# An FFN's elementwise products split otherwise between VectorE and GpSimd, chunk by chunk

## The chip, the cores and the metric

The kernel runs on one core of one Trainium2 chip. The metric is the device time of one execution in microseconds (us); three executions of the kernel before gave 1126.25, 1128.04 and 1131.81, with a median of 1128.04. Times of the profile come from one further execution, taken by the hardware profiler. The engines are named as the profile names them: PE (TensorE, matmuls), DVE (VectorE), ACT (ScalarE), POOL (GpSimd), SP (SyncE, which issues the transfers of the tiles).

## The reference, cut to what matters

A transformer block works on 4096 tokens of width 512 (128 sequences of 32 tokens). A quantized linear layer, layer norm, attention with rotary embedding and an output projection give x1; a router with low-rank experts gives x2; then comes the FFN, the part that the change is about:

```
q, s   = quant(rmsnorm(x2) * w)                # int8 values and a scale per token
gate   = (q @ Wgq.T) * s * wsg                 # 1376 columns
up     = (q @ Wuq.T) * s * wsu                 # 1376 columns
h      = silu(gate) * up
q2, s2 = quant(h)                              # needs max |h| over all 1376 columns
out    = x1 + (q2 @ Wdq.T) * s2 * wsd
```

silu(g) is computed as g * (tanh(g / 2) + 1) / 2. So per element of h there are a scaling of the gate product, a scaling of the up product by wsu, a tanh, the sum tanh + 1, two multiplications and the maximum of absolute values. The token's scale and the factor 1/2 are put into scalars per token.

## The kernel before, in words

The 4096 tokens are 32 tiles of 128 tokens, one token per partition. Four slots (0 to 3) work on one tile each, so eight tiles pass through every slot. A slot owns two PSUM banks B[0] and B[1] of 512 fp32 columns, an area in SBUF and buffers of its own. A setup of about 116 us (weights rounded, transposed, and their scales spread to all partitions) comes first.

A tile's work is cut into 32 stages (STAGES, L39): cond and norm, the attention, x1_T, router and gates, lora, rms, z_T, then the FFN: gate_up0 to gate_up2, hidden0 to hidden2, h_round, h_T, down, out. The 1376 columns of the FFN are three chunks of 512, 512 and 352 columns (FCH, L37), which is what the digits 0 to 2 stand for.

The order of the work is written out by hand. TURNS (L207) is a string of 128 digits; each digit is a slot, which then does its next stage. ENTER (L209) gives the stage with which each slot begins the string, so a slot that begins in the middle finishes one tile and starts the next within the string. ORDER lists slot, stage and a tile offset for each turn, and rounds (L215) runs it: once for the start, once in full, six times as a loop, and a last part for the end. Every engine walks through this same list and does its part of each stage, in this order, waiting on semaphores for the parts of the others. One full pass is called a round here; it does four tiles' worth of work. An engine never takes a later turn's work ahead of an earlier one, so a wait holds all that is queued behind it on that engine.

For chunk n of a slot, the engines do this in the kernel before:

- gate_up n, PE (L1005 to L1013): four matmuls with w_gate into B[0], four with w_up into B[1]. From the second chunk on, each half waits for DVE to have emptied its bank (gu_sc).
- gate_up n, DVE: hid_g = B[0] * gate_s (L828), then hid_u = B[1] * up_s (L830). ACT: hid_t = tanh(hid_g * scale) (L526).
- hidden n, DVE: hid_t = (hid_t + 1) * hid_g (L833), all in SBUF; POOL: hid_u = hid_u * hid_t (L387), which is h up to a scalar. In the stage after it, DVE takes the chunk's maximum of absolute values (L837).
- h_round: DVE makes the scales from the three maxima in tiny operations (L840 to L849), ACT rounds all 1376 columns (L529). h_T: PE transposes (L1020). down: PE (L1028), then DVE's product L852. out: POOL adds x1 (L390), SP stores the tile.

SP's queue is in the same order of turns: the store of a slot's tile waits for POOL's L390, and the load of xT for some slot's next cond (L310) is queued behind it. POOL's operands all lie in SBUF.

Other lines that the prediction speaks of: PE's first matmuls of a tile (cond, L924); PE's transpose of the gated low-rank product (hg_T, L997), which waits for the last of the small DVE operations of router and gates (L780 to L805, L796 and L803 among them); PE's matmuls of pv (L970); DVE's norm product, which reads a bank (L718).

Of the kernel before, what the change touches and what calls it, by code (L numbers as in the profile page):

```python
# [5 lines left out]
def adaln_attn_ffn_kernel(nc, d):  # L6
# [34 lines left out]
              "gate_up0", "gate_up1", "gate_up2", "hidden0", "hidden1", "hidden2", "h_round", "h_T", "down", "out")  # L41

    ctx = ExitStack()
    with ctx:
# [123 lines left out]
        def phase(name, *ns):  # L168
            group, out, before = sems(name), [], 0
            for n in ns:  # L170
# [25 lines left out]
        gu_sc, gu_h = phase("gate_up_dve", 6, 3)  # L196
        h_step = phase("h_step", 10)
# [3 lines left out]
        hid_ok, out_ok = phase("ffn_pool", 3, 1)  # L201
# [5 lines left out]
        TURNS = ("2112301231202031203103021301131223120210320130323012031201323120"  # L207
                 "2132231002332132302123211023031023110301230311203210300130302010")
        ENTER = (15, 9, 1, 7)  # L209
# [115 lines left out]
        def _(pool):  # L325
# [32 lines left out]
            def stage(s, k, it):  # L358
# [25 lines left out]
                for n, (lo, hi) in enumerate(FCH):  # L384
                    if k == f"hidden{n}":
                        pool.wait_ge(gu_h.sem[s], gu_h.done(it, n + 1) if n < 2 else gu_h.phase_done(it))
                        nc.gpsimd.tensor_tensor(hid_u[s][:, lo:hi], hid_u[s][:, lo:hi], hid_t[s][:, lo:hi], ALU.mult).then_inc(hid_ok.sem[s], 1)  # L387
# [8 lines left out]
        def _(act):  # L396
# [64 lines left out]
            def stage(s, k, it):  # L461
# [65 lines left out]
                if k == "h_round":  # L527
                    act.wait_ge(h_step.sem[s], h_step.done(it, 9))
# [16 lines left out]
        def _(dve):  # L545
# [160 lines left out]
            def stage(s, k, it):  # L706
# [118 lines left out]
                for n, (lo, hi) in enumerate(FCH):  # L825
                    if k == f"gate_up{n}":
                        dve.wait_ge(gu_mm.sem[s], gu_mm.done(it, 2 * n + 1))
                        V.tensor_tensor(hid_g[s][:, lo:hi], B[0][:, 0:hi - lo], gate_s[:, lo:hi], ALU.mult).then_inc(gu_sc.sem[s], 1)  # L828
                        dve.wait_ge(gu_mm.sem[s], gu_mm.done(it, 2 * n + 2) if n < 2 else gu_mm.phase_done(it))
                        V.tensor_tensor(hid_u[s][:, lo:hi], B[1][:, 0:hi - lo], up_s[:, lo:hi], ALU.mult).then_inc(gu_sc.sem[s], 1)  # L830
                    if k == f"hidden{n}":
                        dve.wait_ge(gu_tanh.sem[s], gu_tanh.done(it, n + 1))
                        V.scalar_tensor_tensor(hid_t[s][:, lo:hi], hid_t[s][:, lo:hi], 1.0, hid_g[s][:, lo:hi],  # L833
                                               ALU.add, ALU.mult).then_inc(gu_h.sem[s], gu_h.full if n == 2 else 1)
                    if k == f"hidden{n + 1}" or n == 2 and k == "h_round":
                        dve.wait_ge(hid_ok.sem[s], hid_ok.done(it, n + 1))
# [273 lines left out]
```

## Time and profile before

| | us |
|---|---|
| median of three executions | 1128.04 |
| lowest, highest | 1126.25, 1131.81 |
| profiled execution, first to last instruction (span) | 1129.8 |
| PE busy in it | 949.8 (84%) |
| DVE busy | 898.6 (80%) |
| ACT busy | 530.0 (47%) |
| POOL busy | 396.9 (35%) |

The profiled execution's own time is known by its span alone, 1129.8 us, which lies within the three executions. The busy shares are means over the setup, in which PE is mostly idle, and the rounds; the groups of rows below look into one round. A busy PE is one with a matmul in flight. "Waits" name the instruction that came last before an engine went on; the chain follows, from the last instruction backwards, what released each step.

### The profile page before, as it was taken

To read this page: it belongs to the slowest core of one execution; us is meant where nothing else is said; L and a number is where in the kernel's file an instruction comes from. 1 tells how busy PE (TensorE), PEld (TensorE's weight loads), DVE (VectorE), ACT (ScalarE), POOL (GpSimd) and SP (SyncE) were. 2 spreads that over 40 slices of the span, in tenths; PEclk is the share of its full clock that TensorE was granted. 3 is DMA by queue.
4 is the path that set the end of the run, shared out by engine and by line. 5 is a ranking of instruction groups with operands and counts; after the bars stand their busy time and mean duration, and the time that the engine had idled before them with its cause. 6 is when DMAs were issued, how large, how long until landed. Compare 5 with 4: busy or idle time off the path is not lost.

```text
span 1129.8 us, 16847 instructions
## 1 busy us (share of the span) xinstructions
PE 949.8 (84%) x5741; PEld 550.0 (49%) x5741; DVE 898.6 (80%) x2267; ACT 530.0 (47%) x1001; POOL 396.9 (35%) x354
## 2 busy tenths in 40 slices
PE   4125798989898989989898989889898989898995
PEld 1023365545554555445554555445554555445642
DVE  4975687888787877887788877887888878888784
ACT  2065155444454445444454445445554445444543
POOL 2033232245223532345234532344324432354233
PEclk9655999999999999999999999999999999999999
DMA  8044000020000100020000200010001100020000
GB/s 301 19 147 172 0 1 2 1 84 28 1 1 29 67 19 0 0 84 28 0 0 29 83 1 0 28 56 29 0 0 65 47 1 0 28 71 13 1 10 28
DMA packets 20363, 41.72 MB, mean 37 GB/s; under 512 B 2720, under 2 KB 3264, under 8 KB 19792
## 3 DMA queue, kind: packets, MB, share of 16 engines
q1 hardware_dynamic: 19968, 40.21, 10.3%
q0 software_dynamic: 336, 0.88, 0.3%
q8 instruction: 18, 0.29, 0.1%
q14 instruction: 41, 0.34, 0.1%
HBM read 32.69 MB, written 8.39 MB: 36 GB/s over the span
## 4 chain that ended last, share of the span: by engine, by line
PE 38%; DVE 37%; issue 9%; ACT 6%; DMA 5%; POOL 4%; SPq 1%; DVEq 0%; POOLq 0%; ACTq 0%
PE bank L1011 6%; PE bank L924 6%; PE bank L915 5%; DMA xT<-in_x_T 3%; PE bank L1000 3%; PE bank L949 3%; PE bank L994 2%; PE bank L983 2%; PE bank L1028 2%; DVE small L796 2%; DVE area L830 2%; DVE area L833 2%; DVE small L837 2%; PE bank L970 2%; PE bank L957 2%
## 5 line engine op out<-in xcount | busy, mean ns | idle before, releaser
L387 POOL TENSOR_TENSOR area<-area 128x512 f32<-128x512 f32 (+1 forms) x96 | 114.4, 1192 | 251.4 <-DVE area L833 251.4
L924 PE MATMUL bank<-w_eff,xT 128*128 128x512 f32 x256 | 119.1, 610 | 14.3 <-DMA xT<-in_x_T 13.4
L994 PE MATMUL bank<-w_c,area 128*128 128x512 f32 x256 | 115.1, 592 | 0.0
L526 ACT ACTIVATE area<-area,small 128x512 f32<-128x512 f32 (+1 forms) x96 | 64.6, 673 | 87.2 <-DVE area L828 87.2
L1011 PE MATMUL bank<-w_gate,work_bf 128*128 128x512 bf16 (+1 forms) x384 | 90.0, 357 | 13.7 <-DVE area L828 13.1
L364 POOL TENSOR_TENSOR area<-area 128x640 f32<-128x640 f32 x32 | 49.4, 1545 | 137.0 <-DVE area L741 137.0
L1011 PE MATMUL bank<-w_up,work_bf 128*128 128x512 bf16 (+1 forms) x384 | 90.0, 357 | 0.0
L915 PE MATMUL bank<-consts,area 128*128 128x128 f32 x512 | 74.9, 280 | 12.4 <-ACT area L485 11.8
L1028 PE MATMUL bank<-w_down,area 128*128 128x512 bf16 (+1 forms) x352 | 82.2, 382 | 0.0
L924 PEld LDWEIGHTS bank<-w_eff,xT 128*128 128x128 f32 x256 | 47.2, 194 | 70.2 <-issue 48.1
L915 PEld LDWEIGHTS bank<-consts,area 128*128 128x128 f32 x512 | 59.7, 144 | 24.7 <-ACT area L485 21.9
L828 DVE TENSOR_TENSOR area<-bank,gate_s 128x512 f32<-128x512 f32 (+1 forms) x96 | 60.3, 628 | 13.3 <-PE bank L1011 11.8
L380 POOL TENSOR_TENSOR x<-x,xt 128x512 f32<-128x512 f32 x32 | 40.7, 1271 | 84.0 <-issue 84.0
L994 PEld LDWEIGHTS bank<-w_c,area 128*128 128x128 f32 x256 | 46.3, 190 | 45.9 <-issue 45.9
L367 POOL TENSOR_TENSOR area<-area,consts 128x1024 f32<-128x1024 f32 x32 | 61.1, 1909 | 20.6 <-ACT area L475 20.6
L915 PEld LDWEIGHTS bank<-consts,work 128*128 128x128 f32 x384 | 45.4, 141 | 47.1 <-issue 25.8
L833 DVE SCALAR_TENSOR_TENSOR area<-area 128x512 f32<-128x512 f32 (+1 forms) x96 | 66.0, 688 | 0.0
L1020 PE MATMUL bank<-consts,area 128*128 128x128 f32 (+1 forms) x352 | 51.9, 282 | 16.3 <-ACT area L536 11.1
L915 PE MATMUL bank<-consts,work 128*128 128x128 f32 x384 | 59.5, 277 | 6.2 <-ACT work L466 5.2
L830 DVE TENSOR_TENSOR area<-bank,up_s 128x512 f32<-128x512 f32 (+1 forms) x96 | 60.4, 629 | 4.6 <-PE bank L1011 4.1
L949 PE MATMUL bank<-area 128*32 128x256 f32 x1024 | 61.9, 382 | 1.2 <-POOL area L367 1.2
L1011 PEld LDWEIGHTS bank<-w_gate,work_bf 128*128 128x128 bf16 x384 | 36.6, 100 | 53.7 <-issue 34.0
(194 smaller groups left out, 2080.0 us busy)
## 6 DMA issues: line engine op xcount, KB each, us to landing
xT<-in_x_T SPq DMA_DIRECT2D x32, 256.0 KB, 2.7
xt<-in_x_tok SPq DMA_DIRECT2D x32, 256.0 KB, 3.0
out<-work SPq DMA_DIRECT2D x32, 256.0 KB, 2.0
area<-in_ffn_wd SPq DMA_DIRECT2D x4, 688.0 KB, 6.7
area<-in_ffn_wg SPq DMA_DIRECT2D x10, 256.0 KB, 2.7
area<-in_ffn_wu SPq DMA_DIRECT2D x10, 256.0 KB, 2.9
area<-in_w_qkv SPq DMA_DIRECT2D x1, 1536.0 KB, 15.5
consts<-in_consts SPq DMA_DIRECT2D x1, 1034.0 KB, 5.5
```

The costliest lines, as they stand in the source:

```text
L367: nc.gpsimd.tensor_tensor(k_bd[s].rearrange("p (b g q) -> p b g q", b=NB, g=G), k_T[s].rearrange("p (b q) -> p b q", b=NB).unsqueeze(2).to ...
L387: nc.gpsimd.tensor_tensor(hid_u[s][:, lo:hi], hid_u[s][:, lo:hi], hid_t[s][:, lo:hi], ALU.mult).then_inc(hid_ok.sem[s], 1)
L526: A(hid_t[s][:, lo:hi], hid_g[s][:, lo:hi], ACT.Tanh, scale=deq[s][:, 1:2]).then_inc(gu_tanh.sem[s], 1)
L828: V.tensor_tensor(hid_g[s][:, lo:hi], B[0][:, 0:hi - lo], gate_s[:, lo:hi], ALU.mult).then_inc(gu_sc.sem[s], 1)
L830: V.tensor_tensor(hid_u[s][:, lo:hi], B[1][:, 0:hi - lo], up_s[:, lo:hi], ALU.mult).then_inc(gu_sc.sem[s], 1)
L833: V.scalar_tensor_tensor(hid_t[s][:, lo:hi], hid_t[s][:, lo:hi], 1.0, hid_g[s][:, lo:hi], ALU.add, ALU.mult).then_inc(gu_h.sem[s], gu_h.fu ...
L915: last = TR(dst[:, i * P:(i + 1) * P], src[:, i * P:(i + 1) * P], idn)
L924: last = MM(B[0][:, :], xT[s][:, c, :], w_eff[:, c, :], start=c == 0, stop=c == KC - 1)
L949: last = MM(dst[b * SEQ:(b + 1) * SEQ, :], q_T[s][:, q0:q0 + SEQ], k_bd[s][:, b * 256:(b + 1) * 256], start=True, stop=True, tile_position ...
L994: MM(B[0][:, :], x1T[s][:, c, :], w_c2[:, c, 0:D], start=c == 0, stop=False)
L1011: last = MM(B[j][:, 0:hi - lo], work_bf[s][:, c, :], wt[:, c, lo:hi], start=c == 0, stop=c == KC - 1)
L1028: last = MM(B[1][:, :], hid_bf[s][0:n, f, :], w_down[0:n, f, :], start=f == 0, stop=f == FC - 1)
```

## The change

Three of the FFN's elementwise operations per chunk become differently shared. DVE no longer multiplies the up bank by up_s. It forms (tanh + 1) * B[1] with the up product straight from its bank. POOL makes hid_g * up_s in gate_up n, and multiplies the two in hidden n. The result is the same product of four factors. The up bank is now emptied by DVE's operation in hidden n, after the tanh.

The stages change places: gate_up0, hidden0, gate_up1, hidden1, gate_up2, hidden2, so a chunk passes both stages before the next chunk begins. DVE takes the maximum of chunks 0 and 1 in one reduction over 1024 columns (in hidden2, after that chunk's product), and that of chunk 2 in h_round. The counts of the semaphores follow (hid_ok 6 instead of 3 per tile, h_step 9 instead of 10, gu_h is gone). PE's code is untouched: its up half of chunk n + 1 waits for the same count of gu_sc, which now stands for DVE's operation in hidden n.

TURNS and ENTER are new as a whole. A round now begins with slot 0's out, and slots 3, 1 and 2 in gate_up1, gate_up2 and z_T.

```diff
@@ -38,7 +38,7 @@
 
     STAGES = ("cond", "norm", "norm_round", "y_T", "qkv", "rope", "qk_T", "scores", "softmax", "softmax_sum",
               "p_T", "pv", "att", "att_T", "o", "x1_T", "router", "gates", "hg_T", "lora", "rms", "z_T",
-              "gate_up0", "gate_up1", "gate_up2", "hidden0", "hidden1", "hidden2", "h_round", "h_T", "down", "out")
+              "gate_up0", "hidden0", "gate_up1", "hidden1", "gate_up2", "hidden2", "h_round", "h_T", "down", "out")
 
     ctx = ExitStack()
     with ctx:
@@ -193,20 +193,20 @@
         a_step = phase("a_step", 5)
         l_step, hg_ok = phase("router_dve", 10, 1)
         z_step = phase("z_step", 8)
-        gu_sc, gu_h = phase("gate_up_dve", 6, 3)
-        h_step = phase("h_step", 10)
+        gu_sc = phase("gate_up_dve", 6)
+        h_step = phase("h_step", 9)
 
         y_rstd, z_rstd = phase("rstd_pool", 1, 1)
         qk, kbd, vbd, x1_ok = phase("att_pool", 1, 1, 1, 1)
-        hid_ok, out_ok = phase("ffn_pool", 3, 1)
+        hid_ok, out_ok = phase("ffn_pool", 6, 1)
 
         block = ctx.enter_context(nc.Block())
 
 
 
-        TURNS = ("2112301231202031203103021301131223120210320130323012031201323120"
-                 "2132231002332132302123211023031023110301230311203210300130302010")
-        ENTER = (15, 9, 1, 7)
+        TURNS = ("0312313120132320113222301023110301323011232010300130310212012031"
+                 "2330231021023013210310212302100213102031320231032322132013132020")
+        ENTER = (31, 26, 21, 24)
         ORDER, nxt = [], list(ENTER)
         for turn_of in map(int, TURNS):
             ORDER.append((turn_of, STAGES[nxt[turn_of] % len(STAGES)], nxt[turn_of] // len(STAGES)))
@@ -382,8 +382,12 @@
                     pool.wait_ge(z_step.sem[s], z_step.done(it, 1))
                     nc.gpsimd.tensor_tensor(rstd[s][:, 1:2], steps[s][:, 8:9], neg_half[:, :], ALU.pow).then_inc(z_rstd.sem[s], z_rstd.full)
                 for n, (lo, hi) in enumerate(FCH):
+                    if k == f"gate_up{n}":
+                        pool.wait_ge(gu_sc.sem[s], gu_sc.done(it, 2 * n + 1))
+                        nc.gpsimd.tensor_tensor(hid_u[s][:, lo:hi], hid_g[s][:, lo:hi], up_s[:, lo:hi], ALU.mult).then_inc(hid_ok.sem[s], 1)
                     if k == f"hidden{n}":
-                        pool.wait_ge(gu_h.sem[s], gu_h.done(it, n + 1) if n < 2 else gu_h.phase_done(it))
+                        pool.wait_ge(gu_sc.sem[s], gu_sc.done(it, 2 * n + 2) if n < 2 else gu_sc.phase_done(it))
+                        pool.wait_ge(hid_ok.sem[s], hid_ok.done(it, 2 * n + 1))
                         nc.gpsimd.tensor_tensor(hid_u[s][:, lo:hi], hid_u[s][:, lo:hi], hid_t[s][:, lo:hi], ALU.mult).then_inc(hid_ok.sem[s], 1)
                 if k == "out":
                     pool.wait_ge(h_step.sem[s], h_step.phase_done(it))
@@ -525,7 +529,7 @@
                         act.wait_ge(gu_sc.sem[s], gu_sc.done(it, 2 * n + 1))
                         A(hid_t[s][:, lo:hi], hid_g[s][:, lo:hi], ACT.Tanh, scale=deq[s][:, 1:2]).then_inc(gu_tanh.sem[s], 1)
                 if k == "h_round":
-                    act.wait_ge(h_step.sem[s], h_step.done(it, 9))
+                    act.wait_ge(h_step.sem[s], h_step.done(it, 8))
                     A(hid_g[s], hid_u[s], ACT.Copy, scale=q_scale[s][:, 3:4], bias=MAGIC).then_inc(hq.sem[s], 1)
                 if k == "h_T":
                     for b in range(3):
@@ -826,26 +830,27 @@
                     if k == f"gate_up{n}":
                         dve.wait_ge(gu_mm.sem[s], gu_mm.done(it, 2 * n + 1))
                         V.tensor_tensor(hid_g[s][:, lo:hi], B[0][:, 0:hi - lo], gate_s[:, lo:hi], ALU.mult).then_inc(gu_sc.sem[s], 1)
+                    if k == f"hidden{n}":
                         dve.wait_ge(gu_mm.sem[s], gu_mm.done(it, 2 * n + 2) if n < 2 else gu_mm.phase_done(it))
-                        V.tensor_tensor(hid_u[s][:, lo:hi], B[1][:, 0:hi - lo], up_s[:, lo:hi], ALU.mult).then_inc(gu_sc.sem[s], 1)
-                    if k == f"hidden{n}":
                         dve.wait_ge(gu_tanh.sem[s], gu_tanh.done(it, n + 1))
-                        V.scalar_tensor_tensor(hid_t[s][:, lo:hi], hid_t[s][:, lo:hi], 1.0, hid_g[s][:, lo:hi],
-                                               ALU.add, ALU.mult).then_inc(gu_h.sem[s], gu_h.full if n == 2 else 1)
-                    if k == f"hidden{n + 1}" or n == 2 and k == "h_round":
-                        dve.wait_ge(hid_ok.sem[s], hid_ok.done(it, n + 1))
-                        V.tensor_reduce(sm[:, 16 + n:17 + n], hid_u[s][:, lo:hi], AX.X, ALU.max, apply_absolute_value=True).then_inc(h_step.sem[s], 1)
+                        V.scalar_tensor_tensor(hid_t[s][:, lo:hi], hid_t[s][:, lo:hi], 1.0, B[1][:, 0:hi - lo],
+                                               ALU.add, ALU.mult).then_inc(gu_sc.sem[s], gu_sc.full if n == 2 else 1)
+                if k == "hidden2":
+                    dve.wait_ge(hid_ok.sem[s], hid_ok.done(it, 4))
+                    V.tensor_reduce(sm[:, 16:17], hid_u[s][:, 0:1024], AX.X, ALU.max, apply_absolute_value=True).then_inc(h_step.sem[s], 1)
+                    V.tensor_scalar(sm[:, 14:15], deq[s][:, 1:2], sm[:, 11:12], None, ALU.mult).then_inc(h_step.sem[s], 1)
                 if k == "h_round":
+                    dve.wait_ge(hid_ok.sem[s], hid_ok.done(it, 6))
+                    V.tensor_reduce(sm[:, 17:18], hid_u[s][:, 1024:F], AX.X, ALU.max, apply_absolute_value=True).then_inc(h_step.sem[s], 1)
                     dve.wait_ge(h_step.sem[s], h_step.done(it, 3))
-                    V.tensor_reduce(sm[:, 13:14], sm[:, 16:19], AX.X, ALU.max).then_inc(h_step.sem[s], 1)
-                    V.tensor_scalar(sm[:, 14:15], deq[s][:, 1:2], sm[:, 11:12], None, ALU.mult).then_inc(h_step.sem[s], 1)
+                    V.tensor_reduce(sm[:, 13:14], sm[:, 16:18], AX.X, ALU.max).then_inc(h_step.sem[s], 1)
+                    dve.wait_ge(h_step.sem[s], h_step.done(it, 4))
+                    V.tensor_scalar(sm[:, 13:14], sm[:, 13:14], sm[:, 14:15], 1.0 / 127.0, ALU.mult, ALU.mult).then_inc(h_step.sem[s], 1)
                     dve.wait_ge(h_step.sem[s], h_step.done(it, 5))
-                    V.tensor_scalar(sm[:, 13:14], sm[:, 13:14], sm[:, 14:15], 1.0 / 127.0, ALU.mult, ALU.mult).then_inc(h_step.sem[s], 1)
+                    V.tensor_scalar(sq[s][:, 1:2], sm[:, 13:14], 1e-8, None, ALU.max).then_inc(h_step.sem[s], 1)
                     dve.wait_ge(h_step.sem[s], h_step.done(it, 6))
-                    V.tensor_scalar(sq[s][:, 1:2], sm[:, 13:14], 1e-8, None, ALU.max).then_inc(h_step.sem[s], 1)
+                    V.reciprocal(sq[s][:, 2:3], sq[s][:, 1:2]).then_inc(h_step.sem[s], 1)
                     dve.wait_ge(h_step.sem[s], h_step.done(it, 7))
-                    V.reciprocal(sq[s][:, 2:3], sq[s][:, 1:2]).then_inc(h_step.sem[s], 1)
-                    dve.wait_ge(h_step.sem[s], h_step.done(it, 8))
                     V.tensor_scalar(q_scale[s][:, 3:4], sq[s][:, 2:3], sm[:, 14:15], None, ALU.mult).then_inc(h_step.sem[s], 1)
                 if k == "down":
                     dve.wait_ge(d_mm.sem[s], d_mm.phase_done(it))
```

## Rows read from the trace of the kernel before

**Rows 1.** The page's first line, and its chain that ended last, by engine.

```profile
span 1129.8 us, 16847 instructions
...
PE 38%; DVE 37%; issue 9%; ACT 6%; DMA 5%; POOL 4%; SPq 1%; DVEq 0%; POOLq 0%; ACTq 0%
```

**Rows 2.** The chain in order (start, us, what); line L924 of PE.

```profile
496.49 2.65 DMA xT<-in_x_T
...
621.01 2.69 DMA xT<-in_x_T
...
L924 PE MATMUL bank<-w_eff,xT x256: 592/592/1062, 116.3 to 1025.2; 128*128 128x512 f32 x128
```

**Rows 3.** Busy us (x instructions) by stretch of one round, columns as named.

```profile
core 0: us, PE busy (x) PEld busy (x) DVE busy (x) ACT busy (x) POOL busy (x), PEclk, DMA share, GB/s
497.00:550.00 53.00, 45.70 (x327) 27.63 (x324) 42.48 (x107) 23.84 (x47) 23.62 (x18) 1.00 0.13 44
550.00:604.00 54.00, 52.28 (x302) 31.09 (x303) 43.76 (x126) 28.33 (x55) 13.82 (x15) 0.97 0.00 0
604.00:621.50 17.50, 15.04 (x71) 7.41 (x69) 15.62 (x39) 8.65 (x14) 8.98 (x8) 1.00 0.15 49
sum 124.50, PE 113.02 PEld 66.13 DVE 101.85 ACT 60.82 POOL 46.42; mean PE 37.67 PEld 22.04 DVE 33.95 ACT 20.27 POOL 15.47
```

**Rows 4.** PE's waits in this round: us in total, times, longest.

```profile
PE bank L997 <- DVE area L805: 3.6, 3, 2.7
...
PE bank L924 <- DMA xT<-in_x_T: 1.7, 2, 1.3
...
PE bank L1011 <- DVE area L828: 1.4, 1, 1.4
```

**Rows 5.** PE's timeline in this round: start, us, operation [idle before].

```profile
550.24 0.48 PE L997 MATMUL bank<-consts,area 128*128 128x128 f32 x1 [2.72 <-DVE area L805]
...
606.51 1.02 PE L1011 MATMUL bank<-w_gate,work_bf 128*128 128x512 bf16 x4 [1.37 <-DVE area L828]
```

**Rows 6.** The timeline where one slot's chunk passes DVE and ACT.

```profile
585.22 0.68 DVE L828 TENSOR_TENSOR area<-bank,gate_s 128x512 f32<-128x512 f32 x1
...
585.82 0.68 DVE L830 TENSOR_TENSOR area<-bank,up_s 128x512 f32<-128x512 f32 x1
...
585.94 0.72 ACT L526 ACTIVATE area<-area,small 128x512 f32<-128x512 f32 x1 [1.42 <-DVE area L828]
```

**Rows 7.** DVE's groups by line and shape: xcount, busy us, mean ns, idle before.

```profile
L833 DVE SCALAR_TENSOR_TENSOR area<-area 128x512 f32<-128x512 f32 x64 | 49.1, 767 | 0.0
...
L830 DVE TENSOR_TENSOR area<-bank,up_s 128x352 f32<-128x352 f32 x32 | 16.5, 516 | 0.5
...
L796 DVE TENSOR_TENSOR small<-small 128x8 f32<-128x8 f32 x32 | 21.9, 684 | 3.4 <-ACT small L510 2.5
...
L803 DVE TENSOR_SCALAR small<-small 128x8 f32<-128x8 f32 x32 | 17.1, 535 | 1.1
```

**Rows 8.** Four DVE lines: duration in ns, min/median/max.

```profile
L833 DVE SCALAR_TENSOR_TENSOR area<-area x96: 514/681/1352, 200.4 to 1112.6; 128x512 f32<-128x512 f32 x64, 128x352 f32<-128x352 f32 x32
...
L718 DVE SCALAR_TENSOR_TENSOR work<-bank,small,ln_g x32: 739/742/744, 121.1 to 1027.2; 128x512 f32<-128x512 f32 x32
...
L796 DVE TENSOR_TENSOR small<-small x32: 168/680/1208, 171.1 to 1086.3; 128x8 f32<-128x8 f32 x32
...
L803 DVE TENSOR_SCALAR small<-small x32: 231/233/1450, 171.7 to 1087.9; 128x8 f32<-128x8 f32 x32
```

**Rows 9.** The page's group of POOL's product (columns as in rows 7).

```profile
L387 POOL TENSOR_TENSOR area<-area 128x512 f32<-128x512 f32 (+1 forms) x96 | 114.4, 1192 | 251.4 <-DVE area L833 251.4
```

**Rows 10.** PE's groups by line and shape (columns as in rows 7).

```profile
L970 PE MATMUL bank<-area 128*64 128x128 f32 x512 | 35.3, 280 | 0.0
...
L1020 PE MATMUL bank<-consts,area 128*128 128x128 f32 x320 | 48.3, 283 | 16.3 <-ACT area L536 11.1 <-ACT area L529 4.5
...
L1011 PE MATMUL bank<-w_gate,work_bf 128*128 128x352 bf16 x128 | 24.3, 312 | 2.8 <-DVE area L828 2.1
```

## The prediction

> **What bounds the kernel now.** I read the chain of the page first. It is split almost evenly between TensorE (PE, 38%) and VectorE (DVE, 37%), so neither engine alone sets the end [rows 1]. I then needed the length of one round of the turn sequence, since the span is mostly a repetition of it. The chain comes back to the same load of xT after 621.01 - 496.49 = 124.5 us, and the first matmul of a tile starts at 116.3 us [rows 2]. The tiles' part of the span is therefore 1129.8 - 116.3 = 1013.5 us, or 8.14 rounds: whatever the change gives per round counts 8.14 times.
>
> Within one round, the busy times per stretch say who is full where [rows 3]. The sum shows PE busy 113.0 of 124.5 us, DVE 101.9, GpSimd (POOL) 46.4. From 550 to 604, where most of the gate and up matmuls run, PE is busy 52.3 of 54: no change on DVE shortens that stretch as it stands. The loss is in the other two stretches, 7.3 us before 550 and 2.5 us after 604. PE is idle 11.5 us per round; that is the most that any reordering can recover while PE's work stays what it is, 11.5 x 8.14 = 94 us.
>
> The waits of PE in this round name what its idle time was for [rows 4]: 3.6 us for the gates' last product (L805), 1.7 us for xT, 1.4 us for the gate product of an earlier chunk (L828). The largest are at 550.24 (2.72 us, slot 0's hg_T) and 606.51 (1.37 us) [rows 5]. All three lie behind DVE's queue, the xT load through POOL's output add and SP. That is the room this change has.
>
> **The change part by part.**
>
> The up product leaves DVE (L830). Back to back, a 512-wide product delays the next one by 585.82 - 585.22 = 0.60 us, though each lasts 0.68 [rows 6]. The 352-wide one lasts 0.516 [rows 7], so with the same 0.08 overlap it costs 0.43. Per tile that is 2 x 0.60 + 0.43 = 1.63 us, per round of four tiles 6.5 us of DVE's queue, 53 us in all.
>
> The product with (tanh + 1) (L833) stays on DVE but reads the up bank in PSUM. No row has exactly this form. The nearest is L718, a scalar_tensor_tensor with one operand from a bank: 742 ns against L833's median of 681 [rows 8]. That is 0.06 us more each. L833 itself averages 767 at 512 [rows 7] because it sometimes takes up to 1352 ns [rows 8]; L718 never exceeds 744. So plus 0.06 and minus 0.09: I count nothing. The bounds are plus 0.06 and minus 0.09 us, 12 times a round: +0.7 to -1.1 us. A rule of the Trainium skill ("Vector Engine (DVE) Microarchitecture Reference", section "Points that are easy to get wrong") bears on this: a scalar_tensor_tensor with two SBUF sources that are not bf16 runs at half throughput. By that rule the move to PSUM would save about 0.3 us each, 3.6 us a round, and the time would be some 29 us below my sum. L833's median, shorter than L718's, disagrees, and the measurement decides.
>
> POOL takes three products more per tile. L387 is 114.4 us for 32 tiles [rows 9], so 3.6 us per tile, 14.3 us per round: POOL goes from 46.4 to about 60.7 of 124.5. It has the room. A chunk's new product starts at the gate product and runs beside the tanh, so it is over about when DVE's product comes. What is queued behind it on POOL are the other slots' products, the 128x1 powers and the output adds. The latest such place is slot 1's h_round (turn 7 of the new string): POOL there has five operations within six turns, and DVE may wait up to 1 us a round for the last one; I leave that in the range.
>
> More POOL time holds some DVE instructions longer. L796 works on 8 elements and needs 168 ns at best, yet its median is 680 and its worst 1208 [rows 8], about as long as a POOL product; L803 has 231 and 1450. Their means lie 0.52 and 0.30 us above their best [rows 7, 8], 0.8 us per tile. If that grows as POOL's time (60.7 / 46.4 = 1.31), it is 0.25 us per tile and 1.0 us per round. Bounds: nothing, if POOL's added work falls elsewhere in the turns, and 2 x 1.2 us per tile, 9.6 a round less the 3.3 of today, 6.3, if both always wait for a whole product. I take 1.0, as two of four slots' gates stand beside FFN products in the old string and in the new. The Trainium skill, "SBUF — State Buffer", section "Who interferes with whom", says that a VectorE instruction with two SBUF inputs blocks against a GpSimd instruction that reads SBUF, and one with a PSUM input does not. L718's flat 739 to 744 beside L796's spread agrees. It cuts both ways: the 96 L833 leave that contest, and 96 POOL reads enter it.
>
> The wait for tanh. Before, the up product stood between the gate product and what needs the tanh. Now DVE may come to hidden n with nothing between. DVE is free 0.60 us after the gate product's start, at 585.82; the tanh ends at 585.94 + 0.72 = 586.66, another 0.84 us later [rows 6]. In the new string 2 of the 12 pairs per round have no DVE work between (slot 0's first chunk, slot 2's last), 5 have one short operation, 5 are covered: 2 x 0.84 + 5 x about 0.3 = 3.2 us of waiting per round. The up bank is also held until that product, and PE's next up matmuls of the slot wait for it, with all that is queued behind them. In the new string PE has between two gate_ups of a slot always two or more stages of other slots, and the slot's own gate matmuls come first, so I count nothing on PE; where the cover is thinnest (slot 3, turns 0 and 6, with a gate_up2 and a z_T between) a wait of up to 1 us a round is possible.
>
> Two reductions instead of three: one of 1024 for two of 512. The tiny operations are the same but for one place. Nothing, within 0.1 us per tile.
>
> DVE in sum: 101.9 - 6.5 + 1.0, about 96 us per round, besides the 3.2 of waiting. It was not full before, so this is not the gain. The gain is what PE's waits lose:
> - 1.4 us at L1011 goes: the product PE waited for had an up product and a held L833 ahead of it in DVE's queue.
> - 1.7 us for xT goes. Out and load stay in the same order on SP; between slot 1's out and its next cond the new string has one 352-wide gate_up more. Its gate half is 24.3 / 32 = 0.76 us [rows 10], with the up half 1.5; the same for slot 0.
> - Of L805, slot 0's wait falls by the one pv that now stands between router and hg_T, 35.3 / 32 = 1.1 us. Slot 2's gets worse: its h_T (48.3 / 32 = 1.5 us [rows 10]) no longer stands between, and one DVE product of 0.6 less: plus 0.9.
>
> Together -1.4 - 1.7 - 1.1 + 0.9 = -3.3 us per round, x 8.14 = -27 us. The profiled execution's span of 1129.8 is 0.2% above the median of the runs, 1128.0; I take the difference from the median: **1101 us**. All else of the turn string moves too; loop end, setup and DMAs keep their work.
>
> **The rivals.**
>
> *More of it.* If all three named waits go (6.7 us a round, 54 us), 1074. For it: the string is a new order throughout, and slot 3's hg_T gets a gate_up and an o more ahead of it. Against: slot 2's loses cover.
>
> *Nothing.* PE is the bound from 550 to 604, where the freed time lies, and the rest comes back as held DVE instructions: 6.3 us of port waiting eats the 6.5. About 1128, 1122 to 1134. The Trainium skill, "Perfetto Trace Analysis", section "Optimizing Scalar/DVE Operations", warns of just this: moving work from VectorE to GpSimd might not help since they share a read port. For it: L796's median. Against: it takes every L796 and L803 waiting in full, and the new products are not beside most gates.
>
> *Slower: lockstep.* Chunk by chunk, each DVE product waits for its tanh in full: 12 x 0.84 = 10.1 us, less 6.5, plus 1.0, is +4.6 us a round, +37 us: 1165. It decides from 7 exposed pairs on ((6.5 - 1.0) / 0.84). For it: only 5 of 12 are covered well, and ACT may be in another slot's activation when the gate product ends. Against: by the string only 2 are bare, and PE has other slots' matmuls at those places.
>
> **How the numbers follow.** Forecast 0.50 (1086 to 1118), more 0.14, nothing 0.16, slower 0.20. The range 1072 to 1140 leaves out about half of the slower case and part of the better one. Changes within 0.5% (1122.4 to 1133.7) are what a measurement of this kernel can't tell from none. Faster: 0.50 + 0.14 + 0.02 of the third; same 0.14; slower 0.20.
>
> **What would show it.** A round of about 121 us; DVE busy near 96 and POOL near 61 in it; no wait of L1011 on the gate product and little for xT; hg_T's wait smaller in sum. L796 and L803 with means above 900 and 700 speak for the second rival; idle time of the new DVE product, put down to ACT's tanh, of over 6 us a round speaks for lockstep. The prediction is wrong if PE's idle time per round isn't down by 2 us or more.

## The result, and the profile after

Four executions of the changed kernel gave 1054.04 to 1058.88 us, median 1058.76; the kernel before, executed beside it, has a median of 1128.87. The ratio is 0.938, with an interval of 0.934 to 0.941: 70 us faster. The forecast was 1101 with a range of 1072 to 1140. The direction was right; the time lies below the range, and the forecast gain of 27 us was less than half of what came.

The page's first line, busy line and chain of the kernel after, to be read against [rows 1]:

```profile
span 1057.0 us, 16869 instructions
...
PE 928.5 (88%) x5653; PEld 553.3 (52%) x5741; DVE 802.8 (76%) x2139; ACT 531.0 (50%) x1001; POOL 505.7 (48%) x450
...
PE 57%; DVE 22%; issue 7%; POOL 6%; ACT 5%; DMA 2%; DVEq 0%; SPq 0%; POOLq 0%; ACTq 0%
```

The chain went from 38% PE and 37% DVE to 57% and 22%: PE now sets most of the end. A round in the chain (two starts of the same cond matmuls, us, what):

```profile
566.74 3.43 PE bank L929 x8
...
681.18 3.43 PE bank L929 x8
```

That is 114.4 us, where [rows 2] gave 124.5. One such round by stretch (columns as in [rows 3]), and all of PE's waits in it (as in [rows 4]):

```profile
501.10:615.60 114.50, 109.67 (x687) 65.78 (x696) 90.51 (x253) 60.99 (x117) 60.02 (x53) 1.00 0.08 27
```

```profile
PE bank L1025 <- ACT area L540: 1.2, 4, 0.4
PE bank L938 <- ACT work_bf L473: 0.9, 1, 0.9
PE bank L996 <- ACT area L511: 0.8, 1, 0.8
PE bank L929 <- DMA xT<-in_x_T: 0.4, 1, 0.4
PE bank L962 <- DVE area L756: 0.4, 1, 0.4
PE bank L954 <- POOL area L367: 0.3, 1, 0.3
PE bank L1033 <- issue: 0.2, 1, 0.2
```

The listed waits sum to 4.2 us; before, the same list summed to 11.2. The gates' wait (L805 [rows 4], now L809) is absent, and so is the gate product's (L828, now L832); xT (L924, now L929) is down to 0.4. One more is gone that the prediction did not count, this row of the round before:

```profile
PE bank L915 <- ACT area L485: 1.5, 2, 1.3
```

The fall of 7.0 us in waits is most of the round's 10.1. DVE's lines, for [rows 8] (ns, min/median/max; L800 was L796, L807 was L803, L836 is the new product from the up bank; below, L794 was L790 and L797 was L793):

```profile
L800 DVE TENSOR_TENSOR small<-small x32: 168/169/172, 169.8 to 1007.8; 128x8 f32<-128x8 f32 x32
L807 DVE TENSOR_SCALAR small<-small x32: 232/232/235, 170.4 to 1008.4; 128x8 f32<-128x8 f32 x32
L836 DVE SCALAR_TENSOR_TENSOR area<-area,bank x96: 510/677/690, 188.0 to 1040.1; 128x512 f32<-128x512 f32 x64, 128x352 f32<-128x352 f32 x32
```

POOL does more than before (505.7 us for 396.9) and yet the small DVE operations of the gates are held far less: L800 never exceeds 172 ns, where L796 had a median of 680 and a worst of 1208. Of the four operations only L794 is still held, in eight of 32 tiles, to 0.73 us. The timelines show what stands beside them. Before, slot 0's gates, ahead of the 2.72 us wait of [rows 5] (start, us, operation):

```profile
545.10 1.54 POOL L364 TENSOR_TENSOR area<-area 128x640 f32<-128x640 f32 x1 [9.57 <-DVE area L741]
...
545.67 1.00 DVE L790 TENSOR_SCALAR small<-consts,topi 128x8 f32<-128x8 f32 x1
...
546.64 1.04 POOL L373 TENSOR_TENSOR area<-area,consts 128x512 f32<-128x512 f32 x1
...
546.71 1.00 DVE L793 SCALAR_TENSOR_TENSOR small<-consts,topi,small 128x8 f32<-128x8 f32 x1
...
547.85 1.91 POOL L367 TENSOR_TENSOR area<-area,consts 128x1024 f32<-128x1024 f32 x1 [0.17 <-ACT area L475]
...
548.34 1.45 DVE L803 TENSOR_SCALAR small<-small 128x8 f32<-128x8 f32 x1
```

In two other slots it is an FFN product that stands there, and L796 that is held:

```profile
577.62 1.26 POOL L387 TENSOR_TENSOR area<-area 128x512 f32<-128x512 f32 x1 [8.23 <-DVE area L833]
...
577.71 1.19 DVE L796 TENSOR_TENSOR small<-small 128x8 f32<-128x8 f32 x1
```

After, one slot's gates:

```profile
510.62 1.54 POOL L364 TENSOR_TENSOR area<-area 128x640 f32<-128x640 f32 x1 [2.30 <-DVE area L745]
...
513.01 0.23 DVE L794 TENSOR_SCALAR small<-consts,topi 128x8 f32<-128x8 f32 x1
513.28 0.23 DVE L797 SCALAR_TENSOR_TENSOR small<-consts,topi,small 128x8 f32<-128x8 f32 x1
...
514.14 0.23 DVE L807 TENSOR_SCALAR small<-small 128x8 f32<-128x8 f32 x1
...
514.97 1.91 POOL L367 TENSOR_TENSOR area<-area,consts 128x1024 f32<-128x1024 f32 x1 [2.81 <-ACT area L479]
```

Beside slot 0's gates POOL works on another slot's attention (L364, L373, L367): before, three of the gates' operations run beside these and take 1.00, 1.00 and 1.45 us; after, they fall in the gap between 512.16 and 514.97 and take 0.23 each. Over the run before, the time beyond each line's shortest is 22.1 us for L790, L793 and L803, all in slot 0's eight tiles and beside the attention, and 16.5 us for L796, all in 16 tiles of other slots and beside L387. After, 4.0 us are left, in eight tiles, with L794 beside POOL's FFN product L391.

### The profile page after: what moved, and what is told of

Same layout as the page of the kernel before. It is cut to its first block, busy times and chain, and to the rows that moved or that the text cites. A ratio compares the mean times of both kernels' runs of the same rounds, so it can differ in the third digit from the quotient of the medians.

```text
span 1057.0 us, 16869 instructions
## 1 busy us (share of the span) xinstructions
PE 928.5 (88%) x5653; PEld 553.3 (52%) x5741; DVE 802.8 (76%) x2139; ACT 531.0 (50%) x1001; POOL 505.7 (48%) x450
## 4 chain that ended last, share of the span: by engine, by line
PE 57%; DVE 22%; issue 7%; POOL 6%; ACT 5%; DMA 2%; DVEq 0%; SPq 0%; POOLq 0%; ACTq 0%
PE bank L1016 12%; PE bank L999 10%; PE bank L920 7%; PE bank L1033 3%; PE bank L996 3%; PE bank L954 3%; PE bank L1005 3%; PE bank L929 3%; PE bank L962 3%; PE bank L1025 2%; PE bank L988 2%; DVE small L766 2%; DVE work L726 2%; PE bank L975 2%; POOL area L367 1%
## 5 line engine op out<-in xcount | busy, mean ns | idle before, releaser
L387 POOL TENSOR_TENSOR area<-area,up_s 128x512 f32<-128x512 f32 (+1 forms) x96 | 111.2, 1161 | 67.1 <-DVE area L832 66.9
L391 POOL TENSOR_TENSOR area<-area 128x512 f32<-128x512 f32 (+1 forms) x96 | 110.6, 1160 | 47.3 <-DVE area L836 45.4
L929 PE MATMUL bank<-w_eff,xT 128*128 128x512 f32 x256 | 116.8, 600 | 3.5 <-DMA xT<-in_x_T 2.7
L367 POOL TENSOR_TENSOR area<-area,consts 128x1024 f32<-128x1024 f32 x32 | 61.2, 1913 | 58.0 <-ACT area L479 58.0
L1016 PE MATMUL bank<-w_gate,work_bf 128*128 128x512 bf16 (+1 forms) x368 | 87.3, 358 | 0.6 <-issue 0.2
L832 DVE TENSOR_TENSOR area<-bank,gate_s 128x512 f32<-128x512 f32 (+1 forms) x96 | 60.6, 631 | 33.0 <-PE bank L1016 32.7
L1033 PE MATMUL bank<-w_down,area 128*128 128x512 bf16 x336 | 80.1, 383 | 2.1 <-issue 1.7
L364 POOL TENSOR_TENSOR area<-area 128x640 f32<-128x640 f32 x32 | 49.6, 1549 | 63.7 <-DVE area L745 63.7
L929 PEld LDWEIGHTS bank<-w_eff,xT 128*128 128x128 f32 x256 | 46.8, 192 | 56.5 <-issue 46.9
L373 POOL TENSOR_TENSOR area<-area,consts 128x512 f32<-128x512 f32 x32 | 33.3, 1042 | 85.0 <-ACT area L489 85.0
L836 DVE SCALAR_TENSOR_TENSOR area<-area,bank 128x512 f32<-128x512 f32 (+1 forms) x96 | 59.5, 626 | 16.9 <-ACT area L530 16.6
L920 PE MATMUL bank<-consts,area 128*128 128x128 f32 x512 | 71.5, 275 | 0.7
L470 ACT ACTIVATE work<-work,small 128x512 f32<-128x512 f32 x32 | 23.1, 722 | 88.5 <-DVE small L732 88.5
L394 POOL TENSOR_TENSOR work<-work,x 128x512 f32<-128x512 f32 x32 | 43.3, 1354 | 45.2 <-DVE work L857 45.2
```

The lines of the kernel that those rows point to most:

```text
L367: nc.gpsimd.tensor_tensor(k_bd[s].rearrange("p (b g q) -> p b g q", b=NB, g=G), k_T[s].rearrange("p (b q) -> p b q", b=NB).unsqueeze(2).to ...
L387: nc.gpsimd.tensor_tensor(hid_u[s][:, lo:hi], hid_g[s][:, lo:hi], up_s[:, lo:hi], ALU.mult).then_inc(hid_ok.sem[s], 1)
L920: last = TR(dst[:, i * P:(i + 1) * P], src[:, i * P:(i + 1) * P], idn)
L929: last = MM(B[0][:, :], xT[s][:, c, :], w_eff[:, c, :], start=c == 0, stop=c == KC - 1)
L1016: last = MM(B[j][:, 0:hi - lo], work_bf[s][:, c, :], wt[:, c, lo:hi], start=c == 0, stop=c == KC - 1)
L1033: last = MM(B[1][:, :], hid_bf[s][0:n, f, :], w_down[0:n, f, :], start=f == 0, stop=f == FC - 1)
```

## The experiments

Each was timed beside the kernel before, whose own median was between 1125.69 and 1128.87; the ratios are to that one, so a difference between two medians below can be off by some 3 us. "Order" means STAGES, TURNS and ENTER; "split" who makes which product; "reductions" where and in how many pieces DVE takes the maxima. The edits are shown abridged.

| kernel | split | reductions | order | median us | ratio, interval |
|---|---|---|---|---|---|
| before | old | old | old | 1128.87 | 1 |
| e12 | old | new | old | 1124.37 | 0.998, 0.994 to 1.001 |
| e2 | new | new | old TURNS and ENTER, new STAGES | 1147.77 | 1.017, 1.012 to 1.022 |
| e1 | old | old | new | 1080.80 | 0.957, 0.953 to 0.961 |
| e9 | old | new | new | 1063.77 | 0.945, 0.941 to 0.949 |
| e11 | new | old | new | 1063.38 | 0.945, 0.941 to 0.950 |
| after | new | new | new | 1058.76 | 0.938, 0.934 to 0.941 |

**e1, the order alone.** Before, with STAGES, TURNS and ENTER of after, and a semaphore of its own for hidden:

```
-        gu_sc, gu_h = phase("gate_up_dve", 6, 3)
+        gu_sc, gu_h = phase("gate_up_dve", 6), phase("hidden_dve", 3)
-        TURNS = ("2112301231202031...   ENTER = (15, 9, 1, 7)
+        TURNS = ("0312313120132320...   ENTER = (31, 26, 21, 24)
```

> The products as before (up product on DVE, one product on POOL, three reductions), in the new stage order and turn string. Theory A (the gain is DVE's freed queue, 6.5 us per round): most of the gain is gone, 1105 to 1130 us, DVE busy near 97 to 102 per round. Theory B (the gain is the new order, gates that no longer meet POOL's work included): 1060 to 1085 us, with DVE's 8-element operations of the gates at their shortest, 168 and 231 ns.

1080.80: 47 of the 70 us come without moving a product. Its stretch of one round, and its wait of DVE on POOL over the whole run:

```profile
501.00:618.70 117.70, 111.56 (x704) 65.27 (x700) 98.07 (x269) 60.76 (x116) 47.32 (x41) 1.00 0.08 27
```

```profile
DVE small L837 <- POOL area L387: 12.5, 25, 0.8
```

DVE is as full as in [rows 3] less its held operations, and the round is 6.8 us shorter.

**e2, the split in the old string.** After, with the old TURNS and ENTER. STAGES stay the new ones: with the new split the up bank is emptied in hidden n, so that stage has to come before gate_up n + 1.

```
-        TURNS = ("0312313120132320...   ENTER = (31, 26, 21, 24)
+        TURNS = ("2112301231202031...   ENTER = (15, 9, 1, 7)
```

> The new split and the chunk-by-chunk stages, in the old string of slots and its entry stages (a slot's six FFN turns keep their places, so they alternate gate_up and hidden). A: 1085 to 1105 us. B: 1115 to 1140 us, as the gates of slot 0 still meet three POOL operations (mean of the 8-element product still near 680 ns), and the up bank is now freed late.

1147.77, slower than before by 19 us. DVE has 7.4 us less work a round than in [rows 3] (94.48), and that buys nothing: the gates are held just as before (rows: busy us, mean ns, idle before), and PE also waits for POOL's addition that x1_T needs, L380, for which it does not wait before in the same stretch (second fence: PE's waits from 300 to 700 us):

```profile
L800 DVE TENSOR_TENSOR small<-small 128x8 f32<-128x8 f32 x32 | 21.9, 685 | 3.2 <-ACT small L514 2.4
...
L807 DVE TENSOR_SCALAR small<-small 128x8 f32<-128x8 f32 x32 | 17.1, 534 | 1.1
```

```profile
PE bank L1002 <- DVE area L809: 9.2, 6, 2.7
...
PE bank L920 <- POOL x L380: 3.9, 3, 1.3
```

The means 685 and 534 are those of [rows 7] (684 and 535), with 27% more POOL time in the run, and the same POOL operations stand beside them (L391 in the place of L387). So POOL's load does not set them; the order does. The wait for xT is longer, 10.5 us from 300 to 700 us against 7.1 before. How much of the 19 us is the split's and how much the new STAGES' in the old string is not shown.

**e5 and e4, DVE's load by itself.** e5 is before with the up bank copied by ACT instead of multiplied by DVE, and the scale wsu left out; e4 is after with a further DVE pass over each up bank.

```
e5:  -  V.tensor_tensor(hid_u, B[1], up_s, ALU.mult)
     +  A(hid_u, B[1], ACT.Copy)
e4:  +  V.tensor_reduce(spill, B[1], AX.X, ALU.max)      # per chunk, ahead of L836
```

> The kernel before, in its own order, but ACT copies the up bank to SBUF in place of DVE's up product (the scale wsu is left out). DVE loses 6.5 us per round, ACT gains 7, POOL and the order of the stages are as before. A: 1085 to 1105 us. B: 1115 to 1130 us, since PE was full where the products lie and the largest waits stand elsewhere.

> The changed kernel, and DVE reads the up bank once more per chunk behind the gate product (a maximum of 512 or 352 columns that nobody uses, about as long as the old up product), so DVE has its old load in the new order, 7 us per round more. If the split is worth DVE's load alone: about what the old split in the new order gave, 1075 to 1085 us. If it was worth POOL's held products and reductions instead: 1058 to 1065 us.

e5: 1121.98 (0.995, 0.992 to 0.997). Taking the up product off DVE gives about 6 us, with ACT busy 568.3 us instead of 530.0. e4: 1060.96 (0.942, 0.937 to 0.946), with DVE busy 852.1 instead of 802.8: 49 us more DVE work cost 2 us by the medians and 5 by the ratios, which the intervals do not tell from nothing. DVE's load at the chunks is not what the time hangs on.

**e9, e11 and e12, the reductions.** The edit is the one of the change, put into e1 (e9) and into before (e12), and taken out of after (e11). For e9 and e12:

```
-                    if k == f"hidden{n + 1}" or n == 2 and k == "h_round":
-                        V.tensor_reduce(sm[:, 16 + n:17 + n], hid_u[s][:, lo:hi], ...)
+                if k == "hidden2":
+                    V.tensor_reduce(sm[:, 16:17], hid_u[s][:, 0:1024], ...)
+                if k == "h_round":
+                    V.tensor_reduce(sm[:, 17:18], hid_u[s][:, 1024:F], ...)
```

> The old split in the new order, with the changed kernel's reductions (one over 1024 columns in hidden2, one over 352 in h_round). If the 22 us between old and new split in this order come from DVE waiting for POOL at each chunk's reduction: 1058 to 1066 us. If they come from the products themselves (the product of two SBUF operands held by POOL, the up product in the queue): 1075 to 1084.

> The changed kernel with the old three reductions, each in the stage after its chunk's. If the reductions' waits for POOL are what the split is worth in this order: 1072 to 1085 us. If not: 1056 to 1064.

> The kernel before with only the new reductions (one over 1024 columns in hidden2, one over 352 in h_round), old split and old order. If the reductions' waits for POOL cost by themselves, as they do for the old split in the new order (17 us): 1108 to 1116 us. If they only count where a chunk's two stages follow closely: 1122 to 1132.

In the new order they are worth 17 us with the old split (1080.80 to 1063.77; 14 by the ratios) and about 5 with the new (1063.38 to 1058.76; 8 by the ratios); in the old order nothing that can be told. e9 has no wait of a reduction on POOL's product left, where e1 had 12.5 us; before had 1.8 only. With a chunk's hidden right behind its gate_up, a reduction one stage later comes too soon for POOL, and DVE's wait holds all behind it. That this wait is the 17 us is not shown: e11 has 15.2 us of it (after 5.8) and loses only about 5, and from e1 to e9 L833 is also held less (71.4 us busy to 61.8). With e9 and after at 1063.77 and 1058.76, the split itself gives some 5 us (8 by the ratios), at the edge of what these intervals tell apart.

**e7 and e8, slot 0's gates out of POOL's way, in the old order.** Two turns exchanged in the string of before (e7) and of e2 (e8):

```
-        TURNS = ("2112301231202031...
+        TURNS = ("2112301231002231...
```

> The kernel before with one place of its string changed: slot 0's router and gates stand ahead of slot 2's qkv and rope (digits 11 to 14 are 0022 instead of 2020), so POOL's rotary sum and masks no longer run beside slot 0's gates. If the held gates of slot 0 cost their wait (2.7 us of PE per round): 1100 to 1112 us. If that wait only moves on to the next one: 1122 to 1134.

> The new split in the old string with the same place changed. If the old string's held gates are what kept the split from paying: 1118 to 1130 us, some 20 to 28 below the same kernel without the edit. If it is the late freeing of the up bank and the two xT loads: 1140 to 1150.

e7: 1136.96 (1.009, 1.006 to 1.012), e8: 1158.09 (1.027, 1.022 to 1.032), both about 10 us slower than without the exchange. In e7 slot 0's holds are gone, as intended (those of L796 beside L387 stay), and the 2.72 us wait of [rows 5] with them: over the run L997's waits for L805 fell from 28.8 us to 7.0. At the same place PE now waits longer for something else, L940's waits for POOL's L364 rising from 2.4 us to 30.4 (two rounds of PE's timeline; then DVE's rows of the gates):

```profile
549.25 0.33 PE L940 MATMUL bank<-consts,area 128*128 128x128 f32 x1 [3.45 <-POOL area L364]
...
674.97 0.33 PE L940 MATMUL bank<-consts,area 128*128 128x128 f32 x1 [3.45 <-POOL area L364]
```

```profile
L790 DVE TENSOR_SCALAR small<-consts,topi 128x8 f32<-128x8 f32 x32 | 7.4, 233 | 1.1
...
L803 DVE TENSOR_SCALAR small<-small 128x8 f32<-128x8 f32 x32 | 7.4, 232 | 1.1
```

One slot's gates and another's attention wanted DVE and POOL at the same moment; whichever went first, PE waited for the other.

**e3, e6 and e10, POOL work beside the gates of after.** My theory then was that the holds alone made the old order slow. e3 adds two 128x512 additions per tile on POOL beside the gates; e6 two memsets of 1280 columns there; e10 the additions of e3, but only once the gates are over.

```
e3:  + if k == "router": pool.wait_ge(l_step ...); 2 x gpsimd.tensor_tensor(area, ln_g, ln_b, ALU.add)
e6:  + the same place:   2 x gpsimd.memset(area 128x1280, 0.0)
e10: + if k == "gates":  pool.wait_ge(hg_ok ...);  the two additions
```

> The changed kernel with two more POOL additions of 128x512 per tile, started when router's maxima are known, so that they run beside the small operations of router and gates (their result is not used). If the held operations were what the old order paid for: these operations are held 2 to 2.5 us per tile, 8 to 10 us per round, and the time rises by 20 to 60 us (to 1080 to 1120). If only DVE's and PE's load count, the held time is lost in DVE's idle 24 us per round and the time rises by less than 10 us.

> As the run with two POOL additions beside the gates, but POOL writes two stretches of 1280 columns instead (and a 128x1 operation takes the wait), so it is kept about as long without reading two SBUF operands. If the 66 us of that run came from held DVE instructions: below 1075 us, the 8-element operations near 170 to 230 ns. If they came from POOL's own queue (the rotary sum behind the added work): 1090 to 1125 us.

> The changed kernel with the same two POOL additions per tile as in the run beside the gates, but begun when the gates' last product is done, so that POOL has the same work and the small operations of router and gates run free. If held DVE instructions made the 66 us of that run: below 1080 us. If POOL's queue made them (the rotary sum and the masks behind the added 2.5 us): 1095 to 1130.

e3 gave 1125.14, e6 1124.41, e10 1125.53 (0.999). In e3 the gates' operations were held (745 to 942 ns in three of them), and the lost 66 us looked like the price of it. e10 takes that back: its gates take what they take in after and the loss is the same. The gates of e10, and PE's waits from 300 to 700 us:

```profile
L804 DVE TENSOR_TENSOR small<-small 128x8 f32<-128x8 f32 x32 | 5.4, 169 | 1.1
...
L811 DVE TENSOR_SCALAR small<-small 128x8 f32<-128x8 f32 x32 | 7.4, 233 | 1.1
```

```profile
PE bank L979 <- ACT area L498: 7.9, 4, 2.0
PE bank L958 <- POOL area L367: 7.4, 6, 2.1
PE bank L933 <- DMA xT<-in_x_T: 4.9, 6, 2.5
PE bank L924 <- POOL x L380: 4.0, 3, 1.3
```

The additions delay what is queued behind them on POOL (L367, L380), and PE waits for that. The largest of these waits, for ACT's L498, goes back to POOL as well: L498 waits 22.3 us for POOL's L373 over the run, and the same operation of after waits for no POOL operation. POOL, 48% busy in after, has no room there. So e3 and e6 do not show what a hold costs.

**e13, the gates later without POOL.** After, with two maxima over constants on DVE ahead of each tile's gates, 1.21 + 0.68 = 1.89 us:

```
+  V.tensor_reduce(spill, up_s[:, 0:1024], AX.X, ALU.max)
+  V.tensor_reduce(spill, up_s[:, 0:512], AX.X, ALU.max)
```

> The changed kernel with 1.9 us of DVE work put ahead of the gates of each tile (two maxima over 1024 and 512 columns that nobody uses), the length by which POOL held these operations in the run with additions beside them; POOL's queue is unchanged. If the gates' time decides in the new order: 1085 to 1125 us, PE waiting for the gates' last product. If PE has cover for it and the rise of that run was POOL's queue: 1058 to 1070.

1140.97 (1.011, 1.007 to 1.016): all of the gain is gone. The chain, and PE's wait for the gates over the whole run:

```profile
DVE 46%; PE 22%; issue 13%; POOL 8%; ACT 7%; DMA 2%; DVEq 0%; SPq 0%; POOLq 0%; ACTq 0%
```

```profile
PE bank L1005 <- DVE area L812: 55.0, 32, 2.6
```

All 32 tiles wait, 1.7 us each on average. In the new order the gates are just early enough: the gates' last product comes 1.89 us later, and some 0.8 more, as two of the gates' operations average 776 and 380 ns here for 169 and 226, and most of that turns into waiting. 60 us of DVE work here cost 82; 49 us at the chunks (e4) cost 2 to 5.

**e14, two rounds in each pass of the loop.** After, with three passes of two rounds instead of six of one:

```
-            with e.Fori(1, ITERS - 1) as i:
-                for s, k, ahead in ORDER:
+            with e.Fori(0, (ITERS - 2) // 2) as i:
+                for r in (1, 2):
+                    for s, k, ahead in ORDER:
```

> The changed kernel with two rounds per pass of the loop (three passes instead of six). If the loop's end is on the path as the chain has it (3.5 us, three ends fewer): 1046 to 1052 us. If PE works on through it: 1056 to 1061, since PE's waits for what lies behind the loop's end are 0.2 us a round.

1064.0 (0.943, 0.939 to 0.947): not better than after. Nothing is to be had at the loop's end in this way.

## Why the prediction was wrong, point by point

**The bound: right.** PE's idle time was the room, at most 94 us by its own working; 72.8 us of span came, most of it from PE's waits and the stretches behind them. Some came out of PE's busy time, which the bound took as fixed. DVE's 53 us for L830 were rightly kept out of the gain: e5 gives 6 us for them, e4 2 to 5.

**The gates' wait (L805): the step that failed.** The sum had -1.1 for slot 0 and +0.9 for slot 2. Measured: -3.6 a round, all of [rows 4], in e1 as in after. I had counted the cover on PE's side turn by turn (a pv here, an h_T there) and left the gates' own length as it was. It fell at the same time, as the timelines above show, by about the length of slot 0's wait: from the start of L790 to the end of L805 4.51 us before, and 1.76 in the slot shown after. The round fell by 10.1 us and not by the 3.3 of the sum; 3.4 of these 6.8 us are this term. That the holds made slot 0's wait is supported by e7, where both go together, though e7 also moves the gates two turns ahead; how much of the 3.6 us is the gates' length and how much PE's cover is not shown.

**The held operations: wrong in sign.** I let them grow with POOL's busy time: +1.0 us a round. Measured from the four small operations of the gates: L796, L803, L790 and L793 together took 66.0 us, their successors 31.4, with 27% more POOL work. Over 8.14 rounds that is -4.3, and L833's overlong cases add -0.8 (66.0 us for all 96 before, 59.5 for L836); so DVE came to 90.5 us in the round, for the 96 forecast. The bounds that I gave (0 to +6.3) had "nothing, if POOL's added work falls elsewhere" as the lower end; the work that held them before, and could leave them, I left out. Two of four slots' gates did stand beside FFN products before, as I had it, but only one of four does after; and the larger part, the attention's L364, L373 and L367 beside slot 0's L790, L793 and L803, I had not counted at all. As e1 and e2 show, it is the order that puts these beside the gates.

**Waits that were not in the sum.** L485's 1.5 us went as well; smaller ones changed both ways. Of xT's 1.7, 1.3 went; L828's 1.4 went in full.

**What a wait costs beyond itself.** After the 2.72 us wait of this round the granted clock fell to half (rows below), and the next 3.4 us of matmuls took longer. PE's busy time for the round is 113.0 in [rows 3] and 111.6 in e1 with as complete a record: 1.5 us that no list of waits holds. By the clock's rows below it comes to as much, 1.30 x 0.50 + 2.10 x 0.41 = 1.5, an estimate. It is not so in every round: behind the same wait at 800.07 the clock stays up, and from there to the next such wait are 123.2 us, where from 550.24 it is 124.7. Waits (7.0) and this (1.5) make 8.5 of the 10.1 in this round; the remaining 1.6 I cannot place, as 13 of the round's matmul records are missing in after.

**The multiplier.** 8.14 rounds took the start and the end of the run for parts of rounds that shorten alike. They did not: seven full rounds pass in the run, 7 x 10.1 = 70.7, and the setup's end, the start and the end together gave 72.8 - 70.7 = 2.1.

**The reductions: "nothing" was right for the old order only.** e12 shows nothing there. In the new order it is 17 us with the old split and about 5 with the new, by the medians. Whether a term is nothing was asked of the wrong order.

**POOL, the new product, tanh.** POOL at 60.0 in the round (60.7 forecast). L836 at 512 columns averages 682 ns; I had 742 less the saved holds, and the held cases are gone as hoped. Behind it, DVE waits for tanh 2.1 us a round (3.2 forecast) and PE does not wait for the up bank. The Trainium skill, "Vector Engine (DVE) Microarchitecture Reference", section "Points that are easy to get wrong", would have the two-SBUF form at half throughput. Its undisturbed median is 681 [rows 8], with a PSUM operand it is 677 here: the measurement disagrees, and the rival time drawn from it did not come about by that cause.

**The rivals.** "More of it", 1074, was nearest, but it only let the three named waits go, and even that fell short by 15 us. "Nothing" rested on held operations growing with POOL's time; they shrank. "Lockstep" did not come: 4 waits for tanh in the round instead of 7 or more bare pairs. What would have been slower is the split in the old string: e2, +19 us.

**What stays open.** Of the 70 us, by the medians, 47 are the order, 17 the reductions within it, 5 the split within both; by the ratios 48, 14 and 8. Which property of the order gives how much is not shown, STAGES against TURNS included. That gates must be early is shown for the new order (e13); that the holds alone made the old one slow is not: e7 removed one slot's and got another wait, e3 and e6 loaded POOL's queue as well.

## What to carry to other kernels

When a change brings a new order and a new division of work together, predict and try them as separate cells of a table: here the division in the old string loses 19 us, the order alone gains 47, and a small edit is worth 0, 5 or 17 by what stands around it. Room is a matter of place, not of an engine's share: POOL at 48% could not take 2.5 us a tile, DVE at 76% took 1.5 us a tile at a cost of 2 to 5 us in all at one place and lost more than all of 1.9 a tile at another. For each PE wait that is to go, list both sides anew: what covers it, and what the awaited operations run beside.

## What the runs showed of the hardware

The granted clock behind a wait, in the kernel before (columns as in [rows 3], PEclk third from the end):

```profile
550.20:551.50 1.30, 1.26 (x6) 1.26 (x7) 1.20 (x2) 0.28 (x1) 0.00 (x0) 0.50 0.00 0
551.50:553.60 2.10, 2.10 (x10) 1.32 (x9) 0.27 (x1) 1.19 (x2) 0.00 (x0) 0.59 0.00 0
553.60:556.00 2.40, 2.40 (x27) 1.31 (x29) 0.65 (x2) 1.65 (x4) 1.41 (x2) 1.00 0.00 0
```

PE had been idle for 2.72 us. The first stretch is at 0.50 of full speed, the 1.2 GHz level, the second mostly, and the third is back at 2.4. Eight transposes that took 1.09 us elsewhere took 1.92 here. The round of after shown above is at 1.00 throughout. But the fall does not follow each such wait. The same one two rounds later, and the round it lies in:

```profile
800.07 0.33 PE L997 MATMUL bank<-consts,area 128*128 128x128 f32 x1 [2.72 <-DVE area L805]
```

```profile
746.00:870.50 124.50, 112.54 (x702) 65.54 (x701) 102.81 (x271) 60.72 (x116) 46.83 (x41) 1.00 0.08 28
```

Here the granted clock stays at 1.00. So a fall can follow a PE wait of 2.72 us, and what decides whether it does is not shown.

In e6 I took memsets, which read nothing, for a control that would leave DVE's gates alone. Not all of them were left alone. DVE's rows by shape:

```profile
L800 DVE TENSOR_SCALAR small<-consts,topi 128x8 f32<-128x8 f32 x32 | 56.9, 1777 | 1.1
...
L806 DVE TENSOR_TENSOR small<-small 128x8 f32<-128x8 f32 x32 | 5.4, 169 | 1.1
```

The tensor_scalar took up to 2.13 us beside a memset and 0.23 without; the tensor_tensor with two SBUF inputs stayed at 169 ns, also where it ran beside a memset (at 571.82, within the two memsets of 571.58 to 573.85), though in the kernel before it was the one most held (684 mean, [rows 7]). The Trainium skill, "SBUF — State Buffer", section "Who interferes with whom", makes just that distinction: two SBUF inputs contend with a GpSimd instruction that reads, while tensor_scalar can enter a mode that takes the shared pair. The trace agrees: in e6 the scalar_tensor_tensor was held (1.46 us) where it began beside POOL's L365 (L364 in after), which reads, and ran in 0.23 us in the other three tiles of that round.
